# One table's rows of the last tile fetched row by row on SyncE in a recommendation tower

## The edit

SP, after its last load, waits for the id load and for the transpose of the last group of tile 1 (which frees the buffer that tile 3 uses), then for each of the 128 partitions reads one id into a register and issues a DMA of one row (512 bytes), addressed by that register. GpSimd's gather of table 17 in tile 3 is left out, so that it issues 71. TensorE waits for both sources ahead of the last group.

```diff
+        last_rows_in = sem("last_rows_in")
...
             sp.dma_start(w2_sb[:, :, :], w2).then_inc(w2_in, 16)
 
+            sp.wait_ge(ids_in, 16)
+            sp.wait_ge(tr_done, turn(LAST - 2, NG - 1) + 1)
+            f = NT - 1
+            for p in range(P):
+                row = sp.value_load(ids_sb[p:p + 1, LAST, f:f + 1], min_val=0, max_val=tables[f].shape[0] - 1)
+                sp.dma_start(rows[p:p + 1, LAST % 2, f, :], tables[f][bass.ds(row, 1), :]).then_inc(last_rows_in, 16)
+
             sp.wait_ge(y_ready, TILES)
...
                     for f in fs:
+                        if t == LAST and f == NT - 1:
+                            continue
                         pool.indirect_dma_start(
...
                 n = turn(t, g)
-                pe.wait_ge(rows_in[t][g], 16 * len(groups[g]))
+                if t == LAST and g == NG - 1:
+                    pe.wait_ge(rows_in[t][g], 16 * (len(groups[g]) - 1))
+                    pe.wait_ge(last_rows_in, 16 * P)
+                else:
+                    pe.wait_ge(rows_in[t][g], 16 * len(groups[g]))
```

## The program it belongs to

```python
e = jnp.stack([tbl_0[ids[:, 0]], ..., tbl_25[ids[:, 25]]], axis=1)
combined = jnp.concatenate([dense[:, None, :], e], axis=1)         # 512 x 27 x 128
inter = jnp.einsum('bfd,bgd->bfg', combined, combined)
iu, ju = jnp.triu_indices(27, k=1)
h = jnp.concatenate([dense, inter[:, iu, ju], dense], axis=1)      # 512 x 607
h = jnp.maximum(h @ W_top1 + b_top1, 0.0)                          # 512
h = jnp.maximum(h @ W_top2 + b_top2, 0.0)                          # 256
y = h @ W_top3
```

## Baseline

| | us |
|---|---|
| time, median of 3 executions | 124.14 (123.2 to 126.5) |
| profiled execution, its own time | 124.64 |
| its span in the profile | 122.8 |
| POOL (GpSimd) busy | 75.6 (62%) |
| PE busy | 93.6 (76%) |
| ACT busy | 57.5 (47%) |
| DVE busy | 48.2 (39%) |

### Profiler output for the unedited kernel

One profiled execution on the slowest core, in us unless ns is written; L12 is line 12 of the kernel. 1 busy time (PEld: TensorE's weight loads), 2 busy tenths in 40 slices (PEclk: granted clock), 3 DMA queues, 4 the chain that ended last, 5 costly groups with the idle time before them and its releaser, 6 DMA issues.

```text
span 122.8 us, 3369 instructions
## 1 busy us (share of the span) xinstructions
PE 93.6 (76%) x1476; PEld 79.3 (65%) x1476; DVE 48.2 (39%) x101; ACT 57.5 (47%) x91; POOL 75.6 (62%) x79
## 2 busy tenths in 40 slices
PE   5989789999699494737896099489906679749992
PEld 5976668877587383526695089269706559749890
DVE  5393979999979910001800016020260020025200
ACT  4057999999799526331027132602632345102133
POOL 3787888877887788787877777787878720000000
PEclk9999999999999999995999756999996899995999
DMA  1999999899999822121212112121212110000000
GB/s 52 248 253 284 254 235 270 181 222 244 216 284 234 244 80 64 48 69 48 59 53 56 51 51 61 43 69 48 64 43 61 45 43 5 5 5 0 0 0 1
DMA packets 5554, 13.20 MB, mean 107 GB/s; under 512 B 1862, under 2 KB 1862, under 8 KB 5540
## 3 DMA queue, kind: packets, MB, share of 16 engines
q1 hardware_dynamic: 3236, 8.27, 27.0%
q0 software_dynamic: 2304, 4.72, 15.5%
HBM read 12.98 MB, written 0.00 MB: 106 GB/s over the span
## 4 chain that ended last, share of the span: by engine, by line
POOL 54%; PE 19%; issue 18%; DMA 6%; POOLq 1%; ACT 1%; ACTq 0%
POOL rows L196 54%; PE mlp_ps L446 7%; DMA rows<-in_tbl,ids_sb 4%; PE gram_ps L402 3%; PE mlp_ps L421 2%; PE tr_ps L392 2%; DMA ids_sb<-in_ids 1%; PE tr_ps L421 1%; PE gram_ps L421 1%; POOLq L54 1%; PE mlp_ps L471 1%; PE mlp_ps L418 1%; PE tr_ps L418 1%; PE gram_ps L418 0%; ACT h2T L230 0%
## 5 line engine op out<-in xcount | busy, mean ns | idle before, releaser
L196 POOL DMA_INDIRECT rows<-in_tbl,ids_sb x72 | 74.9, 1040 | 22.8 <-issue 21.3
L206 ACT COPY featT<-tr_ps 128x512 f32<-128x512 f32 (+1 forms) x20 | 19.4, 979 | 21.1 <-PE tr_ps L392 20.9
L392 PE MATMUL tr_ps<-ident,rows 128*128 128x128 f32 x72 | 12.9, 302 | 19.6 <-DMA rows<-in_tbl,ids_sb 19.5
L356 DVE TENSOR_SCALAR onehot<-small_ids_sb,row_no 125x512 fp32r<-125x512 int32 x56 | 22.9, 480 | 2.0 <-DMA small_ids_sb<-in_small_ids 2.0
L392 PEld LDWEIGHTS tr_ps<-ident,rows 128*128 128x128 f32 x72 | 8.7, 151 | 23.0 <-DMA rows<-in_tbl,ids_sb 22.2
L485 PE MATMUL gram_ps<-onehot,table_hi 125*128 125x512 f32 x56 | 21.0, 392 | 0.4 <-ACT table_hi L244 0.4
L485 PE MATMUL gram_ps<-onehot,table_lo 125*128 125x512 f32 x56 | 20.9, 390 | 0.0
L315 DVE STREAM_TRANSPOSE gramT<-gram_ps 128x864 f32<-128x864 f32 x4 | 4.3, 1083 | 40.8 <-PE gram_ps L402 40.8
L402 PE MATMUL gram_ps<-featT 128*32 128x27 f32 x1024 | 14.0, 204 | 3.9 <-issue 3.6
L402 PEld LDWEIGHTS gram_ps<-featT 128*32 128x32 f32 x1024 | 12.2, 118 | 6.5 <-issue 5.1
L485 PEld LDWEIGHTS gram_ps<-onehot,table_hi 125*128 125x128 f32 x56 | 10.4, 188 | 2.8 <-ACT table_hi L244 0.6
(11 more groups left out here) (47 smaller groups left out, 78.5 us busy)
## 6 DMA issues: line engine op xcount, KB each, us to landing
table_sb<-in_tbl SPq DMA_DIRECT2D x8, 448.0 KB
small_ids_sb<-in_small_ids SPq DMA_DIRECT2D x8, 256.0 KB, 4.9
rows<-in_tbl,ids_sb POOLq DMA_INDIRECT x72, 2.8
w1p_sb<-in_w_pairs SPq DMA_DIRECT2D x1, 702.0 KB
w1d_sb<-in_w_dense SPq DMA_DIRECT2D x1, 512.0 KB, 8.0
w_sb<-in_w SPq DMA_DIRECT2D x1, 512.0 KB, 12.4
table_sb<-in_tbl SPq DMA_DIRECT2D x8, 52.0 KB
x_sb<-in_dense SPq DMA_DIRECT2D x1, 256.0 KB, 7.9
```

The source lines that it names most:

```text
L196: pool.indirect_dma_start(out=rows[:, t % 2, f, :], out_offset=None, in_=tables[f][:, :], in_offset=bass.IndirectOffsetOnAxis(ap=ids_sb[:, ...
L206: return copy(dst, src)
L356: nc.vector.tensor_scalar(onehot[0:KR, n % OH, :], small_ids_sb[0:KR, i % RAW, :], row_no[0:KR, kind, k:k + 1], None, ALU.is_equal).then_i ...
L392: last = nc.tensor.transpose(tr_ps[:, n % 2, i, :], rows[:, t % 2, f, :], ident[:, :])
```

## On the chip

The kernel now needs 97.0% more time.

The changed kernel takes 243.74 us (median of 10 executions, 242.42 to 244.99) against 124.41 us before (10, 123.16 to 127.24): 1.970 times as long, 95% interval 1.961 to 1.978. The span of the profiled execution is 239.8 us against 122.8 us, 117.0 us more.

What follows compares the result with a forecast made beforehand. SP's 128 serial rows were taken to bound the kernel: 56.6 + 128 x 0.65 = 139.8, landed at 142.4 us, 41.5 us later than before; 124.1 + 41.5 = 165.6 us. Predicted 165 us, range 127 to 204.

Steps and rivals of the forecast that it cites:

- the path: Tile 3's last two transposes wait for SP's 128 rows instead of GpSimd's last gather; release moves from 100.85 to 142.4 us.
- The failed step: On SP ahead of each row's transfer: register load from SBUF and address computation, estimated at 0.35 us a row.
- 41.5 were forecast: Release of the last two transposes, and everything behind it, moves later by 41.5 us, from 100.85 to 142.4 us.
- a gather's 2.56 us: Landing time after SP's last row, taken as slow as a gather's: from 139.8 to 142.4 us.
- The issue itself: SP's issue of each row's transfer plus the gap after it: about 0.30 us at the least.
- The budget: SP's 128 rows between 56.6 and 98.2 us, to be no later than the replaced gather: 41.6 us, 0.325 us each.
- "The load overlaps with the issue before it": Rival on SP: with issues at most 0.3 us, done at 95 us; 122.9 or 121.5 us; within 2% 0.13, faster 0.07.
- The gather saved: On GpSimd, one gather fewer releases the last two transposes at about 99.6 instead of 100.85 us: 1.24 us, 1%.

## Review

### Why the prediction was wrong

The forecast was slower, 165 us with a range of 127 to 204; the measured time is 243.74 us. The direction and the path hold: the last two transposes wait for SP. The size of one term does not.

**Main cause.** SP reads, checks and addresses each of 128 ids in series ahead of each transfer, at 1.257 us a row, from 55.1 us to 216 us; two transposes, and all of TensorE's work behind them, wait until 216.97 us instead of 100.85 us. With addresses fixed in the program and no id read, so that the same 128 transfers are sent without the ids, a row took 0.301 us and the kernel 123.09 us against 123.67 us before. With the id read but unused it was 1.090 us a row and 222.51 us. With eight ids read by one instruction it was 0.787 us a row and 181.92 us.

**The failed step** was the price of the register load and the address ahead of each transfer, put at 0.35 us a row "from GpSimd's 0.30 us of issue between gathers, which also take their ids from SBUF". Measured it is 1.257 - 0.301 = 0.956 us. The likeness was false: GpSimd's gap stands between two instructions that each take 128 ids, while SP executes a load of 485 ns, four small register instructions (152, 18, 37 and 29 ns) and the gaps between them, for one id. Nothing in the trace of before timed such a load, as the prediction said itself, and the range, whose high end was 0.95 us a row for load, address and issue together, was too narrow for a term without a source; 1.257 us lies beyond it.

**The sum, closed.** Of the 117.0 us by which the span grew 41.5 were forecast. The pace, forecast at 0.65 us a row, adds 128 x (1.257 - 0.65) = 77.7. SP's first load came at 55.1 us instead of 56.6, which gives back 1.5. The last row was used 1.0 us after its issue had ended (216.0 to 216.97), where a gather's 2.56 us had been taken, which gives back 1.6. The tail adds 0.9 us: TensorE's clock was at 0.50 after the hole, which cost 2.8 us, and 1.9 us of it came back, most of it where the kernel before had run at a clock of 0.61. 41.5 + 77.7 - 1.5 - 1.6 + 0.9 = 117.0.

**The issue itself** was taken at 0.30 us with its gap, from SP's loads before the change and the 2 KB store (0.26 us). It is 0.301 us. The budget, 0.325 us a row if SP is to be done in time, held as well: the issue alone fits it, with nothing to spare for an id.

**"The load overlaps with the issue before it"**, the way named to the other side, is not what happens: the durations of the six instructions add up to 986 of 1,257 ns and their starts (55.1, 55.6, 55.9, 55.9, 56.0, 56.1 us in the first row) follow one another. In the last rows an issue began at 214.5 us and took 0.26, and the next load began at 214.8.

**The gather saved** was put at 1.24 us, "all there is to win". Even that was too much. With SP out of the way, by fixed addresses or by sending only 32 of the rows, the last transposes came at once, but a 0.63 us wait for VectorE's copies of the pairs appeared ahead of the first layer. From the preceding group of transposes to that layer it was 2.72 us (at a lower clock) and 2.55 us against 2.81 before, so 0.1 to 0.3 us was won there. The times cannot show so little: these two kernels have ratios of 1.005 (1.000 to 1.010) and 0.991 (0.986 to 0.996), one above 1 and one below. The limit could have been read ahead: before, VectorE's copies ended at 100.12 + 0.69 = 100.81 us, just where the last transposes began, so that only these transposes' own 0.27 us stood between the copies and the first layer.

The Trainium skill, in Runtime: NRT & Kernel Launch, section Instruction fetch mechanics, says that a register load costs about 200 ns a register "even for bulk"; the page speaks of loads from HBM that are put around a kernel. The trace does not agree for ids in SBUF: one id took 485 ns, and in one instruction for eight ids each further one 42 ns. By that page's figure the eight-id load would have taken an estimated 1.6 us; it took 0.776 us, and the measurement decides.

### What to carry to other kernels

Work moved to an idle queue still costs its time in that queue: count the instructions for each element (here six, 1.257 us for 512 bytes) and multiply, before calling the queue free. One indirect gather of 128 rows holds GpSimd for 1.25 us; SP needs that for a single row. Between the transposes that free the buffer (56.6 us) and the start of the last gather (98.2 us) about 42 us were available, room for about 33 rows at this pace. A loop over 32 rows cost nothing that the times show. When a last wait is to be removed, look for what ends just before it, since that caps the gain: here VectorE's copies, 0.04 us ahead.

### What the runs showed of the hardware

- A load of one int32 from SBUF into a register of SP took 485 ns (median of 128), one of eight 776 ns. The next instruction of SP began only when it had ended (loads at 55.1, then 55.6 us).
- SP's transfers of 512 bytes with fixed addresses were issued every 0.301 us. 128 of them beside GpSimd's gathers left those at 0.94 us each. With the address from a register, the last row was in use about 1.3 us after its issue began.
- With TensorE idle for 118 us the granted clock was 0.50, and 0.51 in its first 6 us of work. The stretch up to the interactions took 6.74 us instead of 3.94 at a clock of 1.00.
